# In the prologue of a layer, VectorE takes the statistics of all four tiles first; keys and context values move behind the tile loop, and the spreadings go one pair behind each later query group

## The diff under test

In both layers the prologue now has one order. VectorE takes the statistics of tiles 0 to 3 in a row, then (in layer 1) the low part of the query weights, then the low parts of the four transposed tiles. TensorE transposes the four tiles, then makes the keys, then query group 0, the context values, query group 1 with spreadings 0 and 1, group 2 with 2 and 3, group 3 with 4 and 5. The VectorE part of the keys is cut in two functions, `keys` (clearing and scaling) and `keys_low`; layer 1's query weights are no longer inside it. The copy of `region` to `base`, which waits for GpSimd's `token_set`, moves from the head of VectorE's attention to behind `keys_low`. GpSimd no longer waits for layer 0's last stores (`part_stored`) before it makes `token` and clears the key buffer of layer 1.

```diff
--- before.py
+++ after.py
@@ -630,7 +630,6 @@
                 pe.wait_ge(S["const_ready"], 1)
                 if l == 1:
                     keys(l)
-                    context_values(l)
 
                 def step(t, row, S_=None, **st):
                     sc, o, x, early = st["S"], st["O"], st["X"], st["E"]
@@ -780,19 +779,11 @@
                                 probabilities(j)
                             if x:
                                 queries(j)
-                            if start and l == 0 and j == 1:
+                            if start and j == 0:
                                 context_values(l)
-                            if start and l == 0 and j == 2:
-                                spread(l, 0)
-                                spread(l, 1)
-                            if start and l == 0 and j == 3:
-                                spread(l, 2)
-                                spread(l, 3)
-                                spread(l, 4)
-                                spread(l, 5)
-                            if start and l == 1 and j < 3:
-                                spread(l, 2 * j)
-                                spread(l, 2 * j + 1)
+                            if start and j > 0:
+                                spread(l, 2 * j - 2)
+                                spread(l, 2 * j - 1)
                             if o and j < 2:
                                 logits(2 + j)
                             if o and j == 0:
@@ -1021,7 +1012,6 @@
                     start = isinstance(t, int) and t < 0
                     if start and l == 1:
                         query_weights(l)
-                        keys(l)
                     if start:
                         norm(0, 0)
                     elif x:
@@ -1056,6 +1046,7 @@
                             output_weights(l)
                     if start and l == 0:
                         query_weights(l)
+                    if start:
                         keys(l)
                     if o:
                         norm2(3)
@@ -1177,8 +1168,8 @@
                     dve.wait_ge(S["k_ready"], GROUPS * l + g + 1)
                     dve.tensor_scalar(k_one[:, g, :, :], pA[:, g, 0:BATCH * KEYS].rearrange("p (b k) -> p b k", b=BATCH),
                                       bk_c[:, g:g + 1], SCALE, ALU.add, ALU.mult).then_inc(S["k_scaled"], 1)
-                if l == 1:
-                    query_weights(l)
+
+            def keys_low(l):
                 dve.wait_ge(S["k_low_zero"], l + 1)
                 for h in range(HPG):
                     dve.wait_ge(S["k_hi"], HPG * l + h + 1)
@@ -1388,9 +1379,13 @@
                             softmax_top(j)
                         if o and j == 0:
                             values(1)
-                        if start and j < ST - 1:
-                            norm(0, j + 1)
-                        elif x and j == 0:
+                        if start and j == 0:
+                            norm(0, 1)
+                            norm(0, 2)
+                            norm(0, 3)
+                            if l == 1:
+                                query_weights(l)
+                        elif x and not start and j == 0:
                             norm(t + 1, 3)
                         if o:
                             residual(j)
@@ -1412,8 +1407,10 @@
                     if start and l == 0:
                         query_weights(l)
                         keys(l)
-                    if start and l == 1:
-                        context_values(l)
+                    if start:
+                        keys_low(l)
+                        dve.wait_ge(S["token_set"], l + 1)
+                        dve.tensor_copy(base[:, :, :], region[:, :, :]).then_inc(S["rank_done"], 1)
                     for h in range(2):
                         for u in range(2):
                             j = 2 * h + u
@@ -1461,9 +1450,6 @@
                         place()
 
                 dve.wait_ge(S["const_ready"], 1)
-                dve.wait_ge(S["token_set"], l + 1)
-                dve.tensor_copy(base[:, :, :], region[:, :, :]).then_inc(S["rank_done"], 1)
-                dve.wait_ge(S["rank_done"], (NS + 1) * l + 1)
                 pipeline(dve, step)
 
             steps = [0]
@@ -1695,8 +1681,6 @@
             def prepare(l):
                 if l:
                     pool.wait_ge(S["y_ready"], SLOT_TILES * l)
-                    for i in range(XB):
-                        pool.wait_ge(part_stored[i], 16 * all_turns(i, SLOT_TILES * l))
                 pool.iota(token[:, :], [[P, ST]], base=0, channel_multiplier=1, allow_small_or_imprecise_dtypes=True
                           ).then_inc(S["token_set"], 1)
                 pool.memset(f32(kbd_high), 0.0).then_inc(S["k_zero"], 1)
```

## The computation

```python
x = x + xattn0(layernorm(x), ctx, ctx)          # 16 heads of 32, 77 keys
x = x + moe0(layernorm(x))                      # 8 experts, top 2, gelu, hidden 256
x = x + xattn1(layernorm(x), ctx, ctx, mask)    # the same with a mask on the scores
x = x + moe1(layernorm(x))                      # 8 experts, top 2, silu(u) * v, hidden 128

# xattn: q = Q @ Wq + bq, k = K @ Wk + bk, v = V @ Wv + bv, split in heads
# softmax(q k / sqrt(32) (+ mask)) v, then @ Wo + bo
```

## Baseline

| | before |
|---|---|
| median of 3 runs | 1640.47 us (1636.8 to 1641.1) |
| the profiled execution | 1634.82 us, span 1633.0 us |
| busy: TensorE, VectorE, ScalarE, GpSimd | 87%, 69%, 46%, 41% |
| chain that ended last | PE 50%, DVE 20%, issue 9%, DMA 8%, POOL 7%, ACT 6% |
| layer 0, first scores start | 52.76 us |
| layer 1, first scores start | 882.17 us |
| last matmuls of layer 0's experts | end near 832.4 us |
| granted TensorE clock, 0 to 45 us, 45 to 50, 50 to 80 | 1.00, 0.96, 0.50 |
| granted TensorE clock, 845 to 855 us, 855 to 865, 870 to 880 | 1.00, 0.50, 1.00 |

### Profiler output for the unedited kernel

The page is one execution under the profiler, slowest core; times in us unless marked ns, Lnnn a source line. Parts: engine busy times, 40 slices in busy tenths (PEclk is TensorE's granted clock), DMA queues, the critical chain, the costliest instruction groups (busy, mean ns, idle before and its releaser), DMA issues.

```text
span 1633.0 us, 33994 instructions
## 1 busy us (share of the span) xinstructions
PE 1416.5 (87%) x9648; PEld 1241.7 (76%) x9649; DVE 1125.1 (69%) x2340; ACT 753.0 (46%) x1780; POOL 667.2 (41%) x834
## 2 busy tenths in 40 slices
PE   6699999888987699999976888899988975899996
PEld 4588777777876599999955777777777864899785
DVE  5877877777776665555556777778677775777664
ACT  3344444434433433333334676576576563333332
POOL 2233753553454422222231344365356345433233
PEclk9699999999987799999997899999999987999998
DMA  5121341332264667867751013133133136787885
GB/s 166 47 79 33 130 149 69 114 130 85 79 229 149 219 212 241 260 198 211 215 160 32 29 34 127 35 105 128 61 102 109 62 148 214 246 285 243 244 258 165
DMA packets 106024, 236.95 MB, mean 145 GB/s; under 512 B 20493, under 2 KB 20621, under 8 KB 105264
## 3 DMA queue, kind: packets, MB, share of 16 engines
q1 hardware_dynamic: 78832, 150.67, 30.9%
q0 software_dynamic: 27072, 84.77, 13.7%
HBM read 150.70 MB, written 100.56 MB: 154 GB/s over the span
## 4 chain that ended last, share of the span: by engine, by line
PE 50%; DVE 20%; issue 9%; DMA 8%; POOL 7%; ACT 6%; DVEq 1%; SPq 0%; POOLq 0%; ACTq 0%
PE pA L846 13%; PE pW L871 9%; PE pW L710 7%; PE pW L741 7%; DMA second_slots<-plain,slot_u 6%; PE pA L724 4%; PE pA L833 4%; DVE split L1314 3%; ACT plain L947 2%; DVE den L1273 2%; PE pW L669 2%; POOL rstd L1723 2%; DVE less_mx L1263 2%; POOL first_slots L1762 2%; DVE plain L1286 2%
## 5 line engine op out<-in xcount | busy, mean ns | idle before, releaser
L846 PEld LDWEIGHTS pA<-split 128*128 128x128 f32 x1872 | 246.4, 193 | 43.5 <-issue 33.3
L846 PE MATMUL pA<-split 128*128 x1872 | 256.3, 287 | 21.6 <-DVE split L1583 17.2
L669 PE MATMUL pW<-split 128*128 128x512 f32 x768 | 199.7, 411 | 10.6 <-DVE split L1324 10.6
L1583 DVE TENSOR_TENSOR split<-pA,split 128x512 fp32r<-128x512 f32 x156 | 107.6, 690 | 139.5 <-ACT split L1124 139.2
L871 PE MATMUL pW<-split 128*128 x702 | 200.8, 412 | 1.2 <-DVE split L1597 1.0
L710 PE MATMUL pW<-split 128*128 128x512 f32 x768 | 199.6, 410 | 1.4 <-DVE split L1298 1.4
L669 PEld LDWEIGHTS pW<-split 128*128 128x128 f32 x768 | 145.3, 196 | 45.1 <-DVE split L1324 12.1
L1721 POOL TENSOR_SCALAR veps<-mv 128x1 f32<-128x1 f32 x128 | 30.9, 242 | 363.6 <-DVE mv L1242 297.8
L1753 POOL TENSOR_TENSOR plain<-plain,rden 128x1232 f32<-128x1232 f32 x64 | 144.2, 2253 | 79.4 <-DVE rden L1278 79.1
L710 PEld LDWEIGHTS pW<-split 128*128 128x128 f32 x768 | 146.3, 197 | 31.6 <-DVE split L1298 1.8
L741 PE MATMUL pW<-split 103*128 103x256 f32 (+1 forms) x1152 | 158.6, 301 | 7.5 <-DVE split L1314 7.5
(11 more groups left out here) (164 smaller groups left out, 2456.2 us busy)
## 6 DMA issues: line engine op xcount, KB each, us to landing
plain<-first_slots SPq DMA_DIRECT2D x78, 264.0 KB
plain<-half_results SPq DMA_DIRECT2D x78, 260.0 KB
plain<-first_slots SPq DMA_DIRECT2D x78, 256.0 KB, 3.4
plain<-second_slots SPq DMA_DIRECT2D x78, 256.0 KB, 3.3
plain<-x SPq DMA_DIRECT2D x62, 256.0 KB, 3.0
plain<-x_after_layer SPq DMA_DIRECT2D x62, 256.0 KB, 2.9
raw<-L_up SPq DMA_DIRECT2D x16, 512.0 KB, 8.1
first_slots<-x SPq DMA_DIRECT2D x8, 520.0 KB, 5.7
```

The costliest lines, as they stand in the source:

```text
L669: mm = pe.matmul(bank[:, :], oT[a][:, k, j * P:(j + 1) * P], wo[b][:, k, :], start=(k == 0 and i == 0), stop=(k == KD - 1 and i == 2))
L846: mm = pe.matmul(bank, xgT[u % 2][a][:, k, :], w_up[l][b][:, bass.ds(e * (KD * HID) + k * HID, HID)], start=(k == 0 and i == 0), stop=(k = ...
L1583: dve.tensor_tensor(xgT[u % 2][1], pA[:, u % 2, :].rearrange("p (k n) -> p k n", k=KD), f32(xgT[u % 2][0]), ALU.subtract).then_inc(S["xg_l ...
```

## Expected

The two prologues, where TensorE waits for handoffs, were taken as the place of the gain: 8.4 (layer 0) + 4.5 (layer 1) - 1 (clock) = about 12 us of 1640.5, so 1628.5 us, between 1620 and 1636.

## Measured

Faster: a run takes 0.52% less time than it did.

| | before | changed |
|---|---|---|
| median of 20 runs | 1637.29 us (1627.8 to 1644.54) | 1628.28 us (1619.64 to 1637.2) |
| ratio | 1 | 0.9948, 95% interval 0.9929 to 0.9967 |
| profiled execution, its time | 1634.82 us | 1637.2 us |

The changed kernel is faster by about 8.5 us (0.0052 x 1637.3), between 5.4 and 11.6 us. The profiled execution of the changed kernel was the longest of its 20, so its span says nothing of the gain; the prologues inside the two spans can be compared.

What follows compares the result with a forecast made beforehand.

Steps and rivals of the forecast that it cites:

- The main mechanism: Both prologues: no work is removed, the order decides; TensorE waits there for handoffs between VectorE, GpSimd and ScalarE.
- the pace of the query groups: Layer 0, query groups with one pair of spreadings behind each, context values between groups 0 and 1: first scores near 44.3 us.
- the statistics of tiles 2 and 3: Layer 0: 4.4 us apart before; taken in a row at 0.68 us each, four tiles transposed near 14.5 us instead of 20.5.
- Layer 0: 8.4 us less forecast: Layer 0 prologue: first scores near 44.3 us instead of 52.76, about 8.4 us less.
- about 2.5 us of spreadings: Layer 0, behind the last query group: only about 2.5 us of VectorE spreadings left instead of 5.03.
- The keys of layer 1: Layer 1 prologue: 4.44 us of keys lie behind the transpositions instead of under the load of x.
- The step ahead of it: Layer 1: first statistics wait for the load of x, near 839.7 us, not for the keys until 845.42.
- the 853 us forecast: Layer 1: the first query group moves from 861.87 to about 853 us.
- The stretch of layer 1 from query group 0 to the first scores: Layer 1: context values, some 7 us, then three groups with a spreading pair each; scores near 877.7 us instead of 882.17.
- 1 us aside for the clock: Layer 1: a lowered clock in the new gap may take 1 us of the 4.5 us gain.
- 3.5 us forecast: Layer 1 prologue: scores 4.5 us sooner, minus 1 us for a lowered clock.
- The forecast's strongest way to a loss: Layer 1: TensorE idles 838 to 843 us, half clock, keys and context values about 11 us more; about 1646 us; slower: 0.04.

## Looking back

### Why the prediction was right on the outcome, and where it missed

The prediction was 12 us less, 1628.5 us; measured were 1628.28 us and a ratio of 0.9948, about 8.5 us less than the kernel before in the same runs. That the two times agree within 0.3 us is luck: the forecast started from 1640.47 us, 3.2 more than the 1637.29 of the 20 runs, and took off 3.5 us too much. The main mechanism was right and the time within the range; the pace of the query groups was sized too short, and in layer 1 one step rested on a misread diff.

The change acts in the prologue of each layer, the step that prepares its first four tiles and the context's keys and values before the first scores.

**The main cause of the gain: VectorE takes the statistics of all four tiles before it does anything else for the first of them.** Put alone into the kernel before, this brought the run to 0.9914 (0.9887 to 0.9941) of its time, and query group 0, the first of the four groups of matmuls with the query weights, started 6.0 us sooner in layer 0 and 6.5 us in layer 1. Its rows in layer 0, before and with the statistics alone (each row holds groups 0 and 1):

```profile
25.35 5.73 PE L710 MATMUL pW<-split 128*128 128x512 f32 x24
...
19.34 5.72 PE L710 MATMUL pW<-split 128*128 128x512 f32 x24 [0.19 <-issue]
```

Taken out of the changed kernel, all else left, it removed the gain: 1.0009 (0.9992 to 1.0026). The forecast named this mechanism for layer 0: the statistics of tiles 2 and 3, 4.4 us apart, should follow each other at once. They did, 0.86 us apart, and the four tiles were transposed by 13.9 us, where 14.5 was said.

**Layer 0: 8.4 us less forecast, 5.55 measured.** The forecast is about 6 us at the front (up to query group 0) and so 2.4 us behind it. At the front 4.99 came: the keys' matmuls ahead of query group 0 took 6.30 us instead of the 5.34 before, for a reason that stays open (see the last section). Behind it only 0.56 came, from 27.41 to 26.85 us. This is the step that failed: the pace of the query groups. That about 2.5 us of spreadings would be left behind the last group holds (one pair, 2.47 us), but the forecast names only TensorE's and VectorE's work between the groups, not ScalarE's list, which holds the normalisation of step 1's second tile ahead of query group 2. Its statistics stand on VectorE behind the first pair of spreadings. Timeline of the changed kernel, layer 0: the end of these statistics, GpSimd's first operation on them, the normalisation, and ScalarE's part of query groups 2 and 3:

```profile
37.60 0.18 DVE L1233 BATCH_NORM_AGGREGATE mv<-st 128x2 f32<-128x6 f32 x1
...
37.97 0.22 POOL L1705 TENSOR_SCALAR veps<-mv 128x1 f32<-128x1 f32 x1 [3.43 <-DVE mv L1233]
...
39.32 0.82 ACT L997 ACTIVATE plain<-plain,shift,rstd 128x512 f32<-128x512 f32 x1 [3.93 <-POOL shift L1709]
...
40.04 1.25 ACT L961 ACTIVATE split<-pW,bq_c 128x512 fp32r<-128x512 f32 x2
```

Only behind these two and the two further GpSimd operations did ScalarE go on, and group 2, ready at 36.7 us, was taken at 40.04. With that one ScalarE operation put behind group 2, the stretch from query group 0 to the first scores fell by 2.66 us in layer 0 and 2.51 in layer 1 and the ratio to 0.9901 (0.9871 to 0.9931). The Trainium skill, page "Perfetto Trace Analysis", section "Tensor Engine Instruction (MATMUL, LD_WEIGHTS)", says that ScalarE, VectorE and GpSimd are strict first-in, first-out; the trace agrees, with ScalarE idle until 39.32 us while group 2 was ready from 36.7.

The change did not make this wait; it stood in the trace of the kernel before, where VectorE was idle for ScalarE at the same tile's normalisation, 2.95 us in layer 0 and 2.96 in layer 1:

```profile
43.70 0.75 DVE L1304 SCALAR_TENSOR_TENSOR split<-pW,bq_c,split 128x512 fp32r<-128x512 f32 x1 [2.95 <-ACT split L970]
```

**The keys of layer 1: forecast to lie behind the transpositions, 4.44 us on the path. Wrong.** The change leaves them in front in layer 1, where they run at 829.15 us, under the load of x, and cost nothing new. The step ahead of it held: the first statistics of layer 1 waited for the load of x and no longer for VectorE's work on the keys, and came 6.50 us after the last combination of layer 0's experts, 839.0 us on the clock of the kernel before, where 839.7 was said and 845.42 measured before. The first query group came 18.47 us after that combination, which is 850.9 us on the clock of the kernel before, 2.1 us sooner than the 853 us forecast. It was not the whole 4.44 us sooner; a GpSimd operation of tile 2 that was held up 1.85 us (see the last section) is the largest part of the rest that the trace shows.

**The stretch of layer 1 from query group 0 to the first scores: forecast at 24.7 us, measured 28.77.** With ScalarE's normalisation put later it was 2.51 us shorter. The first group itself took 4.96 us, where the same group took 3.01 in layer 0, because TensorE was at half clock after the gap in front of it; that is 1.95 us. The two together are 4.46 us, a little more than the difference of 4.07. The forecast had set 1 us aside for the clock. The two errors on layer 1, the keys and this stretch, partly cancel: 3.5 us forecast with that 1 us taken off, 2.48 measured.

**What layer 1 gave away.** Before, its context values (matmuls that make the attention's values from the context) ran on TensorE while VectorE split weights and keys and no tile was ready; the change puts them between query groups 0 and 1, where everything waits. Put back in front, with all the rest of the change kept, they took the same stretch from 28.77 to 21.81 us, layer 1's prologue from 47.24 to 39.94 us, and the ratio to 0.9885 (0.9854 to 0.9917). So the moved context values were a loss of some 7 us in layer 1, hidden by the statistics' gain; a part of it is the clock, as the gap ahead of the transpositions goes too. In layer 0 no such idle place in front was tried.

**The forecast's strongest way to a loss, 1646 us: TensorE idles, falls to half clock, and keys and context values run at it.** The gap came, 4.55 us of idle TensorE before the first transposition of layer 1, and the clock fell. Windows of the changed kernel (PEclk is the granted clock as a share of full speed):

```profile
core 0: us, PE busy (x) PEld busy (x) DVE busy (x) ACT busy (x) POOL busy (x), PEclk, DMA share, GB/s
835.00:840.00 5.00, 1.57 (x6) 1.17 (x7) 3.59 (x9) 2.11 (x3) 3.15 (x9) 0.73 1.00 281
840.00:845.00 5.00, 2.58 (x12) 1.70 (x10) 3.40 (x4) 2.59 (x4) 2.96 (x4) 0.50 0.69 191
845.00:850.00 5.00, 3.59 (x10) 2.59 (x9) 4.24 (x7) 3.36 (x5) 0.00 (x0) 0.50 0.01 3
850.00:855.00 5.00, 5.00 (x15) 2.40 (x14) 0.87 (x2) 0.69 (x1) 0.00 (x0) 0.90 0.00 0
855.00:860.00 5.00, 5.00 (x16) 2.51 (x15) 3.13 (x6) 0.00 (x0) 0.00 (x0) 1.00 0.00 0
```

But the keys were done by then, at a granted clock of 1.00 (the 2.4 GHz level), and the context values, 7.03 us from 851.53, ran at 1.00 too. Only the transpositions and query group 0 ran at the lower level (0.50, 1.2 GHz). The kernel before paid the same on its own first group (4.64 us). The Trainium skill, page "TensorE: Matmul & The Clock Gate", section "What's actually happening", names the same two levels. The traces agree: the four transpositions of a tile took 1.12 us in a stretch at 0.50 and 0.66 us in one at 1.00.

### What to carry to other kernels

When a chain goes round several in-order engines, let the first one do its short operations for all tiles before it takes up what comes back from the first tile: 3.0 us for each of the last two tiles were lost here only by order (transpositions 4.4 us apart before, 1.4 with the statistics first). Then follow every engine's list through the new order, also that of one that is mostly idle, since one early wait in it (here for next step's tile) stops all that stands behind it. And work that already ran in an idle stretch should stay there; for each part of a reordering, test it alone, because here the gain of one part (12.75 us when put in alone) hid the loss of another (some 7 us).

### What the runs showed of the hardware that was not expected

A GpSimd operation of 128 x 1 elements took 2.12 us instead of 0.27 while VectorE worked on a 128 x 2048 subtraction with both inputs in SBUF. Timeline of the changed kernel, layer 1 (VectorE's operation first, then the shift of tile 2, then the shift of tile 3):

```profile
839.51 2.26 DVE L1183 TENSOR_TENSOR split<-plain,split 128x2048 fp32r<-128x2048 f32 x1
...
839.78 2.12 POOL L1709 TENSOR_SCALAR shift<-mv,rstd 128x1 f32<-128x1 f32 x1 [0.18 <-POOL rstd L1707]
...
843.03 0.27 POOL L1709 TENSOR_SCALAR shift<-mv,rstd 128x1 f32<-128x1 f32 x1 [0.18 <-POOL rstd L1707]
```

It ended 0.13 us after VectorE's operation. Such a pair met in the three variants of the changed kernel too (statistics back, ScalarE's wait later, layer 1's context values in front): 1.97, 2.04 and 2.07 us, each ending 0.13 or 0.14 us after VectorE's. In the kernel before and in the one with the statistics alone the two did not meet, and the shift took 0.27 us. The Trainium skill, page "SBUF — State Buffer", section "Who interferes with whom", says that a VectorE instruction with two SBUF inputs contends with a GpSimd instruction that reads SBUF, and calls the contention for the shared ports an exclusive lock; the traces agree. In the changed kernel it held tile 2 back by 1.85 us; moving the subtraction was not tried.

The same 32 key matmuls of layer 0 took 4.88, 5.25, 5.34, 5.55, 6.30 and 7.00 us in the six profiled kernels, and 4.44 us in layer 1, though the profile gives a granted clock of 1.00 for both. In the two kernels where they took longest (the changed one and the one with layer 1's context values in front) they began just as the load of the keys' bias landed:

```profile
14.33 6.30 PE L603 MATMUL pA<-plain 128*128 128x154 f32 x32 [0.44 <-DMA bk_c<-L_bk]
```

The stretch from the start to query group 0 of layer 0 differs by up to 2.35 us (18.72 to 21.07) between kernels whose order there is the same, so a difference of that size there shows nothing about an edit; the stretch from there to the first scores repeats within 0.03 us (26.85, 26.82, 26.83). Why the matmuls differ was not settled. One hint is that the recorded 1.00 doesn't fit the start of a run: the four transpositions of a tile took 1.08 to 1.12 us there,

```profile
12.78 1.11 PE L680 MATMUL pW<-ident,plain 128*128 128x128 f32 x4 [0.28 <-ACT plain L997]
```

as at half clock in layer 1, and not the 0.66 us that they take in a stretch recorded at 1.00 later, as here in layer 1 of the kernel before:

```profile
850.20 0.66 PE L681 MATMUL pW<-ident,plain 128*128 128x128 f32 x4 [0.75 <-ACT plain L1006]
```

A clock that really rose somewhere within the keys would give the spread; this is argued, not shown.
